# A decoder layer on one core: the cross attention's loops over three batches written out

### Which function is being tuned?

```python
x = x + self_attention(layernorm(x))
q = proj(layernorm(x), Wq); k = proj(ctx, Wk); v = proj(ctx, Wv)   # 16 heads of 8
scores = einsum('bhqd,bhkd->bhqk', q, k) / sqrt(8) + bias[:, None, None, :]
x = x + merge(softmax(scores) @ v) @ Wo.T
x = x + moe(layernorm(x)) + shared(layernorm(x))
```

### What was edited?

On each of the three engines the loop and the straight batches around it are replaced by a Python loop, which writes all batches out as straight code. The functions are the same; all counts are constants. It is the same edit three times:

```diff
@@ TensorE
             iteration(0, -1)
             pe.wait_ge(q2_ok, 4)
-            iteration(0, 0)
-            with pe.Fori(0, 4, 1) as r:
-                for c in (1, 2, 3):
-                    iteration(r, c)
-            for c in (1, 2, 3, 4):
-                iteration(4, c)
+            for i in range(B + 1):
+                iteration(i // 3, i % 3)
@@ ScalarE
             second_queries(1, 2)
-            iteration(0, 0)
-            with act.Fori(0, 4, 1) as r:
-                for c in (1, 2, 3):
-                    iteration(r, c)
-            for c in (1, 2, 3, 4):
-                iteration(4, c)
+            for i in range(B + 1):
+                iteration(i // 3, i % 3)
@@ VectorE
             first_queries(1, 2)
-            iteration(0, 0)
-            with dve.Fori(0, 4, 1) as r:
-                for c in (1, 2, 3):
-                    iteration(r, c)
-            for c in (1, 2, 3, 4):
-                iteration(4, c)
+            for i in range(B + 1):
+                iteration(i // 3, i % 3)
```

### Where does the old version spend its time?

How to read it: one execution, slowest core, us unless ns; L and a number is a source line. 1 busy time by engine, 2 the same in 40 slices (tenths; PEclk the granted TensorE clock), 3 DMA queues, 4 the chain that set the end, 5 groups by cost and what they waited for, 6 DMA issues and landing times.

```text
span 580.7 us, 17674 instructions
## 1 busy us (share of the span) xinstructions
PE 487.3 (84%) x6656; PEld 314.9 (54%) x6656; DVE 390.4 (67%) x616; ACT 333.3 (57%) x715; POOL 276.9 (48%) x217
## 2 busy tenths in 40 slices
PE   2644988768999998699969999699999887689996
PEld 1233666623565665465647666566666665334443
DVE  6971443487967776377765767477777913689995
ACT  2330065432677776477757777477777674345553
POOL 7895621045883584464582674455240050035440
PEclk9865599955699999799998999799999999699998
DMA  4147156005569669848877669818421210012101
GB/s 138 67 105 148 56 156 129 12 12 162 143 136 130 152 145 119 160 123 119 170 157 107 155 138 125 170 38 144 110 80 24 56 47 10 1 29 54 41 0 32
DMA packets 89118, 56.66 MB, mean 98 GB/s; under 512 B 74911, under 2 KB 80343, under 8 KB 89047
## 3 DMA queue, kind: packets, MB, share of 16 engines
q1 hardware_dynamic: 88390, 55.54, 46.6%
q0 software_dynamic: 512, 0.03, 0.1%
q10 hardware_dynamic: 144, 0.03, 0.0%
HBM read 17.01 MB, written 0.46 MB: 30 GB/s over the span
## 4 chain that ended last, share of the span: by engine, by line
PE 53%; DVE 15%; issue 14%; DMA 7%; ACT 5%; POOL 4%; SPq 2%; DVEq 1%; ACTq 0%; POOLq 0%
PE ps L926 14%; PE ps L809 9%; PE ps L903 5%; PE ps L360 5%; PE ps L361 4%; PE ps L362 4%; DMA qsb<-mrow 4%; DVE mx L1534 4%; DVE v L1633 3%; PE ps L785 3%; ACT v L1274 3%; PE ps L812 3%; PE ps L819 2%; DVE xn L1316 2%; DMA ks<-brow 2%
## 5 line engine op out<-in xcount | busy, mean ns | idle before, releaser
L1534 DVE TENSOR_REDUCE mx<-ps 120x2 f32<-120x1000 f32 x192 | 220.9, 1194 | 94.1 <-PE ps L903 94.0
L926 PE MATMUL ps<-qsb,ks 128*125 128x224 f16 x768 | 133.2, 280 | 22.8 <-issue 13.9
L1210 ACT ACTIVATE p<-ps 125x448 f32<-125x448 f32 x192 | 94.4, 549 | 36.0 <-PE ps L926 33.5
L926 PEld LDWEIGHTS ps<-qsb,ks 128*125 128x125 f16 x768 | 78.7, 140 | 62.1 <-ACT p L1210 20.5
L602 POOL TENSOR_TENSOR k<-k,zero 128x500 f16<-128x500 f32 x45 | 45.8, 1017 | 120.7 <-DMA ks<-brow 67.2
L582 POOL TENSOR_TENSOR ch<-ctx,zero 128x1536 f16<-128x1536 f32 x16 | 44.8, 2801 | 23.1 <-issue 19.6
L592 POOL TENSOR_TENSOR ch<-ctx,ch 128x1536 f16<-128x1536 f32 x16 | 53.7, 3357 | 4.2 <-DMA ct<-ch 3.1
L1210 ACT ACTIVATE wnat<-ps 125x448 f32<-125x448 f32 x96 | 47.0, 541 | 14.1 <-PE ps L926 13.7
L606 POOL TENSOR_TENSOR k<-k 128x500 f16<-128x500 f32 x45 | 51.0, 1134 | 3.5
L903 PE MATMUL ps<-ks,qsb 31*64 31x500 f16 (+1 forms) x768 | 46.5, 417 | 5.8 <-DVE mx L1534 4.1
L809 PE MATMUL ps<-p,v 125*27 125x168 f32 x896 | 49.7, 312 | 0.4 <-DVE v L1440 0.4
(11 more groups left out here) (195 smaller groups left out, 986.6 us busy)
## 6 DMA issues: line engine op xcount, KB each, us to landing
ks<-k SPq DMA_DIRECT2D x48, 375.0 KB
ctx<-in_ctx SPq DMA_DIRECT2D x16, 750.0 KB
ks<-in_L_ffn_W SPq DMA_DIRECT2D x48, 64.0 KB, 1.9
qsb<-late SPq DMA_DIRECT2D x32, 56.0 KB, 3.1
ks<-brow SPq DMA_DIRECT2D x32, 46.9 KB
qs<-late SPq DMA_DIRECT2D x8, 168.0 KB, 3.6
qsb<-qd SPq DMA_DIRECT2D x16, 56.0 KB, 2.5
qs<-qd SPq DMA_DIRECT2D x4, 168.0 KB, 3.8
```

The lines of the kernel that those rows point to most:

```text
L926: last = mm(stb[half][0:KP, 224 * (g % 2):224 * (g % 2) + 224], ks[c % 3][:, g, KP * s:KP * s + KP], qsb[c % 3][:, HG * g:HG * g + HG].rea ...
L1210: A(p[s % 4][0:KP, 448 * half:448 * half + 448], stb[half][0:KP, 0:448], ACT.Exp, scale=SCALE).then_inc(exp_done, 1)
L1534: V.tensor_reduce(mx[:, h:h + 2, k // 2], mxb[0:120, 2 * pair:2 * pair + 2, 0:CH], axis=AX.X, op=ALU.max).then_inc(mx_read, 1)
```

### How fast was the old version?

| What | Value |
|---|---|
| Median of 3 runs | 584.52 us (578.23 to 588.66) |
| The profiled execution, its own time | 582.42 us |
| Its span in the profile | 580.7 us |
| Instructions | 17,674 |
| TensorE matmul busy | 487.3 us (84%) |
| VectorE busy | 390.4 us (67%) |
| ScalarE busy | 333.3 us (57%) |
| GpSimd busy | 276.9 us (48%) |
| Chain that ended last | PE 53%, DVE 15%, issue 14%, DMA 7% |

### Faster or slower?

The kernel now needs 2.0% less time.

Ten runs of the changed kernel have a median of 569.8 us (565.85 to 575.17), ten of the kernel before 583.11 us. The medians lie 13.3 us apart. In some executions a kernel takes over 1.5% longer than in its fastest one; the ratios leave these out, and without them the means lie 11.5 us apart (580.7 and 569.2). The ratio is 0.9802, with a 95% interval of 0.9758 to 0.9846: faster, but whether by over 2% cannot be told. The profiled execution took 566.14 us, with a span of 564.4 us.

A forecast was written before the change was run, and what follows sets the result against it. TensorE was taken to set the pace in the cross attention. Removing three loop turns saves 9.8 us of stops and about 5.0 us of slower matmuls, 14.8 us in sum, so 584.5 becomes 570 us, range 563 to 578.

The forecast's parts named there:

- foretold gain of 14.8 us: Cross attention: 9.8 us of stops at three turns plus about 5.0 us of slower matmuls, from 584.5 to 570 us.
- TensorE stops three times for 4.6 us at the turns: Cross-attention loop turns: TensorE stops of 4.65, 4.57 and 4.66 us; with deductions, 2.63 + (4.57 - 1.03) + (4.66 - 1.03) = 9.8 us go.
- the waits for the maxima that would remain there: At the turns TensorE would still wait for the row of maxima, 1.03 us as at the entry without a turn.
- The matmuls run slower after a stop: From first scores to first selection of heads after a turn: on average 1.65 us more, about 5.0 us for three turns.
- Part of the gain may be given back: Cross attention, transfer engines busy three quarters: rows of maxima may come later against a TensorE that no longer pauses; no size.
- The other side: Straight code fetched as slowly as a turn's target: 4.6 us at some ten more batch borders, about 630 us; slower by over 2%: 0.05.

### Why was the prediction right in its sum, and which steps missed?

The main cause of the measured gain is TensorE's loop: with TensorE alone written out the kernel took 567.96 us (0.9819 of the time before), as much as the whole change brings (569.8 us, 0.9802); with only ScalarE and VectorE written out it took 580.6 us (0.9968, interval 0.9913 to 1.0023), no difference that can be told.

The time of 570 us was met (569.8 us), but with luck: the start of 584.5 us was a median of three and lay above that of ten (583.1 us), the foretold gain of 14.8 us lay above the measured 11.5 to 13.3 us, and inside the sum misses cancel. The heads are selected once per batch, and the time from one selection to the next splits each profiled execution. A step of straight code that waits for nothing is 19.05 us; 13 steps would be 247.65 us. The 13 steps, and what lies above that, in us:

| Written out | 13 steps | Turns of TensorE | Counts from registers | Other waits and stops |
|---|---|---|---|---|
| nothing (before) | 278.5 | 19.2 | 5.5 | 6.1 |
| all three engines | 264.5 | 0 | 0 | 16.8 |
| TensorE alone | 265.0 | 0 | 5.5 | 11.9 |
| ScalarE, VectorE | 274.0 | 20.4 | 0 | 5.9 |

(Turns: what the three steps that hold one last beyond an undisturbed one, which is 19.52 us where ScalarE and VectorE are in their loops; before, they last 27.64, 25.19 and 26.63 us, and 1.65 us of the first, a wait for queries ahead of the turn, is counted with the waits. Counts: eleven steps of 0.47 us and one of 0.31. Other: the rest, with the low clock behind such waits; in the second row waits that transfers end are 12.8 us of it, in the first 2.9 us are short stops inside a pass that nothing in the profile ends. Each row is one execution, so differences of a few us between rows can be chance: the last row's execution took 575.4 us where its kernel's median is 580.6.)

Point by point:

- *TensorE stops three times for 4.6 us at the turns; less the waits for the maxima that would remain there, 9.8 us go.* The stops are right: all 13.9 us of them are gone after, and with two passes of six batches one of 4.9 us is left. The term missed: it kept 4.1 us as waits for the row of maxima at the three turns, but in the changed kernel TensorE no longer stands at these three batches; it stands at others. The Trainium skill, Runtime: NRT & Kernel Launch, section Instruction fetch mechanics, says that a taken branch to a target outside the window of code at hand has to wait until that code is fetched. The traces agree as far as they go: a stop at each turn, at its start a packet on the queue that brings instructions, 58 of these packets with TensorE in its loop of four passes against 49 without, and no stop of more than 0.53 us on TensorE without a releaser in straight code of the same stage. That the stop is the fetch and nothing else was not isolated; the stops stayed, at 4.4 us or less, when key transfers were made lighter.
- *The matmuls run slower after a stop, 5.0 us in all.* Right, in kind and in size: what the turn steps last longer, less the stops and the wait for queries, is 1.8, 1.1 and 2.5 us, 5.4 in all, and the granted clock behind the stops averaged 0.72, 0.81 and 0.66, against 1.00 in the rest of the batch behind the second turn.
- *Nothing is said of the semaphore counts that the loops compute in registers.* They cost 0.47 us per batch, 5.5 us in the stage, and they are not TensorE's: they stayed with TensorE straight (19.52 us per batch) and went with the other two straight (19.04).
- *Part of the gain may be given back, as rows of maxima come later.* This was named but not sized, and it is the largest miss: other waits and stops grew from 6.1 to 16.8 us, and TensorE's waits for the row of maxima from 1.6 to 10.9 us. The turns had been pauses in which transfers caught up: in the second one they moved 261 GB/s, against 133 in the rest of that batch. With key transfers made lighter in both kernels, the waits for the maxima after the change are 5.0 us in place of 10.9, and the same change brings 16.4 us (576.48 to 560.06) in place of 13.3.
- *The other side: straight code might stop as long at each batch border, for about 630 us.* It did not: no stop of that kind is left.

So the 13 steps got shorter by 19.2 + 5.5 - 10.7 = 14.0 us. In the terms of the sum of 14.8 us, rounded: 4.1 more for the stops, 0.4 more for the low clock and 5.5 for the counts, less 10.7 for waits. The spans of these two executions differ by 16.3 us; the other 2.2 us lie ahead of the first selection and behind the last. Writing out ScalarE and VectorE as well takes away 5.5 us of counts, and 4.9 us of it comes back as waits (11.9 to 16.8): where transfers set the pace, a faster engine only waits sooner. The times of whole executions fit this: nothing is gained over TensorE alone (569.8 and 567.96 us).

### What carries over to other kernels?

Look in the chain of waits for equal idle times without a releaser that recur at a loop's period, and find the engine whose loop owns them: writing out that engine alone brought all of it here. Before adding up such stops, ask which transfers used them to catch up, and size the wait that comes instead; a chain that splits one stop between a transfer and "issue" hides part of it. A mark that comes once per batch, such as one line's start, measures the parts more surely than busy shares do.

### What was not expected of the hardware?

A turn of TensorE's loop stops it for 4.2 to 5.5 us in all these runs. Bodies of the loop can also hold short stops, of up to 2.4 us, that nothing in the profile ends; with key transfers lighter one came some 4 to 5 us behind the end of a turn's stop, in the kernel before others lay well away from the turns. Their cause stays open. The Trainium skill, Advanced Engine Details and Errata, section Control Flow Timing, has a compare-and-branch at about 108 ns; the measured stop of 4.6 us at these large bodies is some forty times that, so by this figure the branch itself is not the cost. ScalarE and VectorE turned at the same batch borders as TensorE, and in the run in which they alone kept their loops no such stop was seen on TensorE.
